# Four joined edits and three-word sorted edges in a graph network's kernel

## The chip, the cores and the metric

The kernel runs on one core of a Trainium2 chip. The metric is the device time of one execution in microseconds, the median of several runs. The profile is one more execution, recorded by the hardware; its engines are PE (TensorE), DVE (VectorE), ACT (ScalarE), POOL (GpSimd) and SP (SyncE, which here only issues DMA).

## The reference

Four graph networks one after the other on 6250 nodes and 106250 edges, with a layer norm, ReLU and a residual around each. The edges come sorted by `dst`.

```python
batch0 = jnp.zeros((6250,), jnp.int32)
h = jnp.maximum(_layernorm(x, axis=-1), 0.0)
x = x + _L0_gnn_ref(h, Wq, Wk, Wv, Wo, edge_index)             # attention per edge, 4 heads
h = jnp.maximum(_layernorm(x, axis=-1), 0.0)
x = x + _L1_gnn_ref(h, edge_index, edge_weight, batch0, ...)   # five GCN layers with graph norm
h = jnp.maximum(_layernorm(x, axis=-1), 0.0)
x = x + _L2_gnn_ref(h, src, dst, ...)                          # the gradient of an energy
h = jnp.maximum(_layernorm(x, axis=-1), 0.0)
x = x + _L3_gnn_ref(h, L3_gnn_W, L3_gnn_b, src, dst)           # mean over neighbours
```

In L1, `gcn` is `segment_sum((h @ W)[s] * coef, t) + b`, five times. L2 takes the gradient of a scalar, with an edge network `U` (three layers, tanh and ReLU) on sums over both ends of each edge, segment sums of its gradient by `src` and by `dst`, and two attention-like passes over all pairs of nodes ("attend" forwards, "back" backwards).

## The kernel before, in words

Nodes are padded to 6400 = 128 partitions x 50 (`NT`), edges to 128 x 832 (`J`); the edges are handled in 26 steps of 32 columns (`CJ`). Sums over edges are done in two ways. **Dense:** the edges are written into a table of 6400 x 8192 words in HBM (`cells_w` with the edge weights, `cells_c` and `cells_t` with counts and their transpose), by 832 puts of POOL for each table (an indirect DMA of 128 elements of one word each, `put`, line 437). `dense_pe` (line 615) then multiplies: for each of 50 tiles of 128 rows (and for gcn a 51st, `HOT`), SP loads 128 x 6400 words (`tiles_sp`, line 604, load at 609) into a tile buffer, and PE does 28 matmuls with 64 features, or 32 with 32 features (line 624). A tile buffer is free when its matmuls are done (`tile_done`); `DENSE` (line 371) gives each pass 3 or 2 buffers. **By runs:** a scan over the edges in sorted order gives running sums, which are written out and fetched back at each node's last edge.

The order of the stages matters here. POOL sorts the edges by `src` (`sort_pool`): SORTED holds one row of four words for each edge (`src`, `dst`, the weight, its place), put from `SDWE`. Between gcn2 and gcn3, ACT reads it back (`cells_act`, line 1138), in its stream right behind the norm of layer 2. DVE works out the cells (`cells_dve`, line 1064) in buffers at 12800 to 18636 of the arena, which is where the third tile buffer would lie, and then POOL does 832 puts into `cells_c` and 832 into `cells_t`, while PE and SP are at gcn3.

"Attend" and "back" take 200 pieces each, of 1600 columns: ACT makes tanh (line 759), exp (761) and square (763); for every fourth piece (`squared_late`) DVE makes the square (776). DVE multiplies twice (772, 778), PE sums (787), SP loads half tiles (815).

The U network (`umlp`, 26 steps): POOL first gathers `a2` for each edge, 52 chunks of 16 fetches; each step then has PE, ACT and DVE work on 32 columns, and stores its gradient as `d_edges` (`DE`). POOL goes on to move `d_edges` into the order by `dst`, as table XD: 52 chunks; for each it loads 16 columns (`load`, line 2117, three stages), and makes 16 puts of 64 words. `load(c + 2)` is issued before the puts of chunk c, and waits until chunk c - 1 has landed, since it takes its buffer. After chunk 16 POOL does the end of `umlp` (one put, 50 fetches). Beside chunks 17 to 51, PE turns the results into features ("H" and "D", line 691, 100 calls each), runs three layers (661), "GK" (673), and the dense pass dh1 on `cells_t` (50 tiles). SP issues all of dh1's tile loads and then those of dsum, for which all puts must have landed.

"dsum" (26 steps) is the segment sum of XD by `dst`: ACT sets the mask in PSUM (line 536) and copies the loaded 64 x 32 words into `DM` by feature (540); DVE scans them (558); ACT copies the result out (545) and stores it. There is one `DM` and one mask.

Of the kernel before, what the change touches and what calls it, by code (L numbers as in the profile page):

```python
# [5 lines left out]
F32, I32, BF16 = mybir.dt.float32, mybir.dt.int32, mybir.dt.bfloat16  # L6
# [69 lines left out]
def build(nc, x_in, src_in, dst_in, src_t_in, w_in, weights_in, vectors_in, out):  # L76
    ctx = ExitStack()
    with ctx:
# [134 lines left out]
        SORTED = dram("sorted", (EP + 2, 4))  # L213
# [26 lines left out]
        SDWE = region(39836, 4 * J)  # L240
# [31 lines left out]
        E4 = region(12800, 4 * (J + 2))  # L272
        EQS, EQD, SUM_C = region(16136, J + 1), region(16970, J + 1), region(17804, J)
        INTS = region(16136, J).bitcast(I32)
# [42 lines left out]
        DM, DOUT = region(41188, 2048), [region(19200, 2048), region(32100, 2048)]  # L317
# [53 lines left out]
        DENSE = [("gcn1", 3, NT + 1), ("gcn2", 3, NT + 1), ("gcn3", 2, NT + 1), ("gcn4", 2, NT + 1), ("gcn5", 2, NT + 1),  # L371
# [377 lines left out]
        def squared_late(b):  # L749

            return b == 3

        def weigh_act(act, name, own):
            for k, b, _, phase, t, h in pieces(name, (0, 1)):
# [7 lines left out]
                if not squared_late(b):  # L762
                    last = act.activation(TANH[b], TANH[b], ACT.Square)  # L763
                last.then_inc(S["weights_made"], 1)

        def weigh_dve(dve, name, phase):
            for k, b, i, _, _, h in pieces(name, (phase,)):
# [7 lines left out]
                if squared_late(b):  # L775
                    dve.tensor_tensor(TANH[b], TANH[b], TANH[b], ALU.mult)
# [175 lines left out]
        def sort_pool(pool):  # L952
            for c in range(J):
                if c % GROUP == 0:
                    pool.wait_ge(S["places_made"], c // GROUP + 3)
                put(pool, SORTED, pos_q[:, GROUP + c:GROUP + c + 1], SDWE[:, 4 * c:4 * c + 4]).then_inc(S["sorted"], 16)

# [106 lines left out]
        def cells_dve(dve):  # L1064
            dve.wait_ge(S["zeroed"], 16 * 2 * NT)
            dve.wait_ge(S["xk_filled"], 16 * 52)
            dve.wait_ge(S["sorted_read"], 16 * 5)
            dve.memset(ONES_J, 1.0)
            dve.memset(LAST_J, 0.0)
            dve.tensor_scalar(INT2, E_I2, PITCH - 1, None, ALU.bitwise_and)  # L1070
            e4 = E4.rearrange("p (j k) -> p j k", k=4)
            now, before = slice(1, J + 2), slice(0, J + 1)
            here = slice(1, J + 1)
            dve.tensor_tensor(EQS, e4[:, now, 0], e4[:, before, 0], ALU.is_equal)
            dve.tensor_tensor(EQD, e4[:, now, 1], e4[:, before, 1], ALU.is_equal)
# [5 lines left out]
            dve.tensor_copy(OS.same[:], EQS[:, 0:J])  # L1081
# [3 lines left out]
            dve.tensor_tensor_scan(SUM_C, EQD[:, 0:J], ONES_J, 0.0, ALU.mult, ALU.add)  # L1085
            dve.tensor_tensor_scan(LEAD, EQD[:, 0:J], LAST_J, 1.0, ALU.mult, ALU.add)
            dve.tensor_scalar(INTS, E_I2, 13, None, ALU.arith_shift_right)
# [5 lines left out]
            dve.tensor_scalar(LAST_J, EQD[:, 1:J + 1], -1.0, 1.0, ALU.mult, ALU.add)  # L1093
            dve.tensor_scalar(DUMP_S, INTS, float(DUMP), None, ALU.add)
# [17 lines left out]
            dve.tensor_tensor(INTS, PICK, DUMP_S, ALU.add)  # L1112
            dve.tensor_tensor(INT2, PICK2, DUMP_D, ALU.add)
            dve.drain()
            dve.tensor_scalar(cell_d, INTS, 13, None, ALU.logical_shift_left)
# [12 lines left out]
            dve.tensor_tensor(INTS, PICK, DUMP_S, ALU.add)  # L1128
            dve.tensor_tensor(INT2, PICK2, DUMP_D, ALU.add)
            dve.drain()  # L1130
            dve.tensor_scalar(cell_s, INTS, 13, None, ALU.logical_shift_left)
            dve.tensor_copy(dst_s, e4[:, here, 1])
            dve.tensor_copy(at_d, e4[:, here, 3])
# [4 lines left out]
        def cells_act(act):  # L1138

            act.wait_ge(S["sorted"], 16 * J)  # L1140
            e4 = E4.rearrange("p (j k) -> p j k", k=4)
# [128 lines left out]
        def _(dve):  # L1270
# [46 lines left out]
            edges = SDWE.rearrange("p (c k) -> p c k", k=4)  # L1317
            for i in range(13):
# [5 lines left out]
                dve.tensor_copy(edges[:, at, 1], bank[2 + i % 2][:, 0:64])  # L1324
                dve.tensor_copy(edges[:, at, 2], bank[2 + i % 2][:, 64:P]).then_inc(S["edges_taken"], 1)
# [4 lines left out]
            dve.tensor_copy(edges[:, :, 3], SDW_I)  # L1330
# [442 lines left out]
        def _(act):  # L1773
# [95 lines left out]
            with act.Fori(0, IT) as it:  # L1869
                for b in range(2):  # L1870
                    prepare_act(act, "dsum", OD, it, b, (DM, 64), MASK, 32, DX[b])
                    act.wait_ge(S[f"stored{b}"], it * 16 + STORED["dsum"])
                    finish_act(act, "dsum", it, b, 64, R[64], DM, DOUT[b])
# [163 lines left out]
        def _(pool):  # L2037
# [95 lines left out]
        def _(sp):  # L2133
# [22 lines left out]
            for r in (0, EP + 1):  # L2156
                sp.dma_start(SORTED[r:r + 1, :], side[0][0:1, 0:4]).then_inc(S["filled"], 16)
# [154 lines left out]
```

## Time and profile before

| | us |
|---|---|
| median of 3 runs (14439.49 to 14526.97) | 14476.57 |
| the profiled execution | 14513.92 |
| its span, first to last instruction | 14512.1 |
| mean granted TensorE clock, share of full speed | 0.635 |

The profile gives busy time by engine, windows over stretches with the same columns, waits with what ended them, a timeline of single instructions, and the DMA queues with packets and bytes. Times on a timeline count from the span's start. "Idle before" is time in which an engine stood before the instruction, with what released it; "issue" means nothing that the profile shows.

### The profile page before, as it was taken

How to read it: one execution, taken by the hardware profiler on the slowest of the kernel's cores; microseconds unless marked ns; L12 is line 12 of the kernel's file. 1: busy time of each engine (PE TensorE's matmuls, PEld its weight loads, DVE VectorE, ACT ScalarE, POOL GpSimd, SP SyncE). 2: the span in 40 equal slices, each digit the busy share in tenths (PEclk: the TensorE clock that was granted, in tenths of full speed). 3: DMA queues.
4: the chain of work that ended last, by engine and by line, in shares of the span. 5: the costliest groups of instructions: out<-in, count | busy, mean ns of one | idle time of the engine just before them, and what ended most of it. 6: DMA issues, size and time to landing. Idle time of an engine off the chain costs nothing.

```text
span 14512.1 us, 89214 instructions
## 1 busy us (share of the span) xinstructions
PE 5658.6 (39%) x33607; PEld 2598.6 (18%) x33607; DVE 4615.9 (32%) x6087; ACT 2849.1 (20%) x2186; POOL 6329.5 (44%) x6251
## 2 busy tenths in 40 slices
PE   0000000046656732222247557644421424306765
PEld 0000000045542210000012112211421411102221
DVE  4565500034430010000000049900842810027970
ACT  0111000000000000000000039900521600147960
POOL 5555577755540067777740000022876776410000
PEclk5555555555557965555568778966655756658887
DMA  5444220067879931111138875567432536734558
GB/s 192 153 172 162 78 43 21 21 220 286 295 285 405 425 110 40 46 37 46 46 145 367 358 271 185 186 257 280 180 127 87 198 103 232 304 122 161 184 190 382
DMA packets 747819, 2685.46 MB, mean 185 GB/s; under 512 B 195960, under 2 KB 405995, under 8 KB 664792
## 3 DMA queue, kind: packets, MB, share of 16 engines
q1 hardware_dynamic: 517666, 2380.87, 42.7%
q0 software_dynamic: 213744, 171.80, 4.8%
q10 hardware_dynamic: 16070, 128.24, 2.2%
q8 instruction: 216, 3.54, 0.1%
q14 instruction: 123, 1.01, 0.0%
HBM read 1913.69 MB, written 766.75 MB: 185 GB/s over the span
## 4 chain that ended last, share of the span: by engine, by line
another core or an unknown queue 34%; DMA 13%; issue 13%; PE 11%; ACT 10%; DVE 8%; ACTq 4%; POOL 4%; DVEq 2%; SPq 0%; POOLq 0%
DMA arena<-cells_w 8%; PE ps L624 5%; ACT arena L761 4%; ACTq L760 4%; POOL arena L434 3%; ACT arena L759 3%; DMA arena<-cells_c 2%; PE ps L939 2%; DMA arena<-cells_t 1%; DVE arena L558 1%; DVE arena L828 1%; PE ps L918 1%; ACT arena L545 1%; PE ps L912 1%
## 5 line engine op out<-in xcount | busy, mean ns | idle before, releaser
L624 PE MATMUL ps<-arena 128*32 128x400 f32 (+2 forms) x12200 | 2607.9, 713 | 3081.3 <-issue 1471.7
L624 PEld LDWEIGHTS ps<-arena 128*32 128x32 f32 (+1 forms) x12200 | 709.3, 153 | 4975.0 <-issue 3096.5
L787 PE MATMUL ps<-arena 128*33 128x400 f32 x6400 | 1235.0, 534 | 552.8 <-DVE arena L778 551.3
L437 POOL DMA_INDIRECT cells_c<-arena x832 | 843.4, 1014 | 1177.3 <-DVEq L202 879.7
L642 DVE COPY carry<-ps 64x128 f32<-64x128 f32 (+1 forms) x5 | 1.5, 295 | 4047.3 <-PE ps L624 4047.3
L437 POOL DMA_INDIRECT sorted<-arena x832 | 806.9, 970 | 569.9 <-DVE arena L900 299.4
L434 POOL DMA_INDIRECT arena<-t_kv,idx x832 | 802.7, 965 | 568.2 <-DMA idx<-in_src 317.7
L437 POOL DMA_INDIRECT cells_t<-arena x832 | 889.6, 1069 | 275.2 <-issue 275.2
L434 POOL DMA_INDIRECT arena<-t_a,arena x832 | 881.3, 1059 | 278.3 <-issue 278.3
L437 POOL DMA_INDIRECT xd<-arena x832 | 881.0, 1059 | 256.1 <-issue 253.4
L437 POOL DMA_INDIRECT cells_w<-arena x832 | 852.4, 1025 | 287.6 <-issue 287.6
L434 POOL DMA_INDIRECT ends_s<-upto_rows_s,last_s x1 | 1.0, 988 | 2034.8 <-DMA upto_rows_s<-upto_s 2034.8
L1213 ACT ACTIVATE norm_cols<-norm_cols 128x1 f32<-128x1 f32 x5 | 1.0, 203 | 4252.0 <-DVE norm_cols L1195 4252.0
L918 PE MATMUL ps<-arena 128*128 128x150 bf16 (+3 forms) x1456 | 219.4, 292 | 1563.9 <-ACT arena L950 893.9
L772 DVE TENSOR_TENSOR arena<-arena 128x1600 f32<-128x1600 f32 x400 | 727.8, 1819 | 100.2 <-ACT arena L763 66.9
L778 DVE SCALAR_TENSOR_TENSOR arena<-arena 128x1600 f32<-128x1600 f32 x400 | 730.1, 1825 | 33.3 <-issue 2.2
L761 ACT ACTIVATE arena<-arena,half 128x1600 f32<-128x1600 f32 x400 | 651.7, 1629 | 27.8 <-issue 0.3
L787 PEld LDWEIGHTS ps<-arena 128*33 128x33 f32 x6400 | 366.5, 117 | 1418.2 <-DVE arena L778 730.3
L842 PE MATMUL ps<-arena 128*128 128x50 bf16 x832 | 72.4, 219 | 1379.2 <-DVE arena L830 933.2
L558 DVE TENSOR_TENSOR_SCAN arena<-ps,arena 128x512 f32<-128x512 f32 (+2 forms) x494 | 591.2, 1261 | 11.1 <-issue 3.7
L950 ACT COPY arena<-ps 128x200 f32<-128x200 f32 x208 | 67.8, 326 | 2345.4 <-remote 1524.5
L763 ACT ACTIVATE arena<-arena 128x1600 f32<-128x1600 f32 x300 | 456.2, 1521 | 0.0
(515 smaller groups left out, 8712.7 us busy)
## 6 DMA issues: line engine op xcount, KB each, us to landing
arena<-cells_w SPq DMA_DIRECT2D x250, 3200.0 KB, 17.2
arena<-cells_c SPq DMA_DIRECT2D x100, 3200.0 KB, 18.2
cells_w<-arena SPq DMA_DIRECT2D x50, 3200.0 KB
cells_c<-arena SPq DMA_DIRECT2D x50, 3200.0 KB
cells_t<-arena SPq DMA_DIRECT2D x50, 3200.0 KB
arena<-cells_c SPq DMA_DIRECT2D x100, 1600.0 KB, 6.6
arena<-cells_t SPq DMA_DIRECT2D x50, 3200.0 KB
arena<-cells_t SPq DMA_DIRECT2D x100, 1600.0 KB, 6.6
```

Of the source, the lines that this page charges most:

```text
L434: return pool.indirect_dma_start(dst, None, table, bass.IndirectOffsetOnAxis(ap=index, axis=0))
L437: return pool.indirect_dma_start(table, bass.IndirectOffsetOnAxis(ap=index, axis=0), source, None)
L558: dve.tensor_tensor_scan(to[:, piece], mask[:, 0:n * CJ], buf[:, piece], 0.0, ALU.mult, ALU.add)
L624: mm = pe.matmul(bank[base + k][g * f:(g + 1) * f, 0:m], rows_of, tile[:, g * width + at:g * width + at + m], start=first, stop=last, skip ...
L759: act.activation(groups_of(TANH[b]), piece_of(OTHER[phase], h), ACT.Tanh, bias=own[:, t:t + 1])
L760: act.drain()
L761: last = act.activation(EXPO[b], TANH[b], ACT.Exp, scale=0.5, bias=half[:])
L763: last = act.activation(TANH[b], TANH[b], ACT.Square)
L772: last = dve.tensor_tensor(groups_of(EXPO[b]), groups_of(EXPO[b]), piece_of(PART[p], h), ALU.mult)
L778: dve.scalar_tensor_tensor(TANH[b], TANH[b], -1.0, EXPO[b], ALU.add, ALU.mult).then_inc(S["weighed"], 1)
L787: last = pe.matmul(bank[4 * kind + 2 * h + c][64 * g:64 * g + 33, 0:400], own[:, t, :], moving[:, at:at + 400], start=t == 0, stop=t == NT ...
L918: return pe.matmul(bank[4][:, a * NT:b * NT].rearrange("p (c h) -> p c h", h=NT), hot_lo[k % 2][:, i * P:(i + 1) * P], hot_hi[k % 2][:, i ...
```

## The change

gcn3, gcn4 and gcn5 get three tile buffers. To make room, SORTED has rows of three words (the weight is left out), and `E3` lies at 22400, in the buffer of the features `FM`, so ACT reads it only when PE has made all of nm3 from `FM`. The loads of `cells_w` get `max_dma_last_dim=NR`, which makes four descriptors of 6400 B of each row of 25600 B. In attend ACT makes every square. POOL's `load(c + 2)` is issued in the middle of chunk c's puts. dsum has two `DM` and two masks; DVE copies half of the features in, ACT the other half.

```diff
-                 ... ("gcn3", 2, NT + 1), ("gcn4", 2, NT + 1), ("gcn5", 2, NT + 1),
+                 ... ("gcn3", 3, NT + 1), ("gcn4", 3, NT + 1), ("gcn5", 3, NT + 1),
...
-                sp.dma_start(TILE[b], source, max_dma_last_dim=4 * NR).then_inc(S[f"tile{b}"], 16)
+                sp.dma_start(TILE[b], source, max_dma_last_dim=NR if table == "w" else 4 * NR).then_inc(S[f"tile{b}"], 16)
...
-        def squared_late(b):
+        def squared_late(name, b):
 
-            return b == 3
+            return name == "back" and b == 3
...
-        SORTED = dram("sorted", (EP + 2, 4))
+        SORTED = dram("sorted", (EP + 2, 3))
-        E4 = region(12800, 4 * (J + 2))
+        E3 = region(22400, 3 * (J + 2))
...
         def cells_act(act):
 
             act.wait_ge(S["sorted"], 16 * J)
+            act.wait_ge(S["fm_made"], STEP["nm3"] + 7)
...
             for c in range(52):
-                if c + 2 < 52:
-                    load(c + 2)
                 pool.wait_ge(S[f"to_give{c % STAGES}"], 16 * (c // STAGES + 1))
                 for j in range(16):
+                    if j == 8 and c + 2 < 52:
+                        load(c + 2)
                     put(pool, XD, at_d[:, 16 * c + j:16 * c + j + 1],
...
-            begin(dve, carry[:, 0:64], MASK)
-            with dve.Fori(0, IT) as it:
-                for b in range(2):
-                    await_prepared(dve, "dsum", it, b)
-                    dve.sem_inc(S[f"free{b}"], 1)
-                    scan(dve, MASK, DM, 64, carry).then_inc(S["scanned"], 1)
-                    dve.drain()
+            begin(dve, carry[:, 0:64], *DMASK)
+            def half_turned(k):
+                dve.wait_ge(S[f"loaded{k % 2}"], LOADED["dsum"] + LOADS["dsum"] * (k // 2 + 1))
+                if k >= 2:
+                    dve.wait_ge(S["dsum_out"], k - 1)
+                dve.tensor_copy(by_feature(DM[k % 2], 32), rows(DX[k % 2], 64).rearrange("p j f -> p f j")[:, 0:32, :])
+            half_turned(0)
+            for k in range(2 * IT):
+                b = k % 2
+                dve.wait_ge(S["prepared"], PREPARED["dsum"] + k + 1)
+                dve.drain()
+                dve.sem_inc(S[f"free{b}"], 1)
+                scan(dve, DMASK[b], DM[b], 64, carry, goes_on=firsts[b][:]).then_inc(S["scanned"], 1)
+                if k + 1 < 2 * IT:
+                    half_turned(k + 1)
+                dve.drain()
...
+            def before_scan_act(k):
+                b = k % 2
+                act.wait_ge(S["scanned"], SCANNED["dsum"] + max(1, k))
+                act.copy(by_feature(DMASK[b], 32)[:, :, 1:CJ],
+                         OD.same[:, k * CJ + 1:(k + 1) * CJ].unsqueeze(1).broadcast_to([P, 32, CJ - 1]))
+                act.copy(firsts[b][:], OD.same[:, k * CJ:k * CJ + 1])
+                act.wait_ge(S[f"loaded{b}"], LOADED["dsum"] + LOADS["dsum"] * (k // 2 + 1))
+                act.copy(by_feature(DM[b], 32, 32), rows(DX[b], 64).rearrange("p j f -> p f j")[:, 32:64, :]).then_inc(S["prepared"], 1)
+            def after_scan_act(k):
+                b = k % 2
+                act.wait_ge(S["scanned"], SCANNED["dsum"] + k + 2)
+                act.wait_ge(S[f"stored{b}"], STORED["dsum"] + 16 * (k // 2))
+                act.copy(rows(DOUT[b], 64), turned(DM[b], 64)).then_inc(S["dsum_out"], 1)
+                act.drain()
+                act.dma_start(by_edge(R[64])[:, step(k), :], rows(DOUT[b], 64)).then_inc(S[f"stored{b}"], 16)
+            before_scan_act(0)
+            before_scan_act(1)
+            for k in range(2 * IT):
+                after_scan_act(k)
+                if k + 2 < 2 * IT:
+                    before_scan_act(k + 2)
```

The rest follows from the three-word rows: `SDE` for `SDWE` (no copy of the weights, 13 fewer on DVE), the temporaries of `cells_dve` moved to other places, and the comparison of a partition's last edge with its successor made by one more operation.

## Rows read from the trace of the kernel before

**Rows 1.** The page's first part: busy time, share of the span, instructions.
```profile
PE 5658.6 (39%) x33607; PEld 2598.6 (18%) x33607; DVE 4615.9 (32%) x6087; ACT 2849.1 (20%) x2186; POOL 6329.5 (44%) x6251
```

**Rows 2.** Windows of gcn2 to gcn5: length, PE, PEld, DVE, ACT, POOL, clock, DMA, GB/s.
```profile
4687.00:5061.00 374.00, 297.18 (x1400) 100.55 (x1396) 0.10 (x1) 0.00 (x0) 0.00 (x0) 0.95 0.99 423
5097.00:5189.00 92.00, 65.82 (x278) 22.02 (x279) 34.43 (x44) 0.00 (x0) 34.59 (x32) 0.87 0.78 286
5189.00:7468.00 2279.00, 627.18 (x814) 126.45 (x813) 0.00 (x0) 0.00 (x0) 1698.41 (x1633) 0.51 0.12 42
7614.00:8054.00 440.00, 325.43 (x1400) 107.79 (x1397) 0.20 (x1) 0.00 (x0) 0.00 (x0) 0.88 0.89 365
8091.00:8509.00 418.00, 224.07 (x1588) 61.81 (x1580) 0.09 (x1) 0.00 (x0) 0.00 (x0) 0.72 0.95 384
```

**Rows 3.** Timeline of PE inside the slow stretch (start, us, instruction, idle before).
```profile
5426.35 0.91 PE L624 MATMUL ps<-arena 128*64 128x452 f32 x1 [1.89 <-issue]
```

**Rows 4.** DMA queue 1 in 4280:4600 and in 8700:9300: packets, MB, share.
```profile
q1 hardware_dynamic: 6042, 137.47, 100.2%
...
q1 hardware_dynamic: 70728, 111.43, 55.0%
```

**Rows 5.** Timeline between gcn2 and gcn3: ACT's read of SORTED, PE's nm3.
```profile
5081.97 0.34 ACTq L1143 DMA_DIRECT2D arena<-sorted  x1
...
5085.07 11.46 PE L673 MATMUL ps<-weights,arena 64*64 64x64 f32 x200 [4.80 <-ACT arena L1215]
```

**Rows 6.** Attend: one window over it, and its squares on ACT (groups of 8560:8980).
```profile
8560.00:9420.00 860.00, 612.17 (x3498) 190.02 (x3500) 788.97 (x461) 825.00 (x538) 0.00 (x0) 0.92 0.57 194
...
L763 ACT ACTIVATE arena<-arena 128x1600 f32<-128x1600 f32 x73 | 111.0, 1520 | 0.0
```

**Rows 7.** Waits of POOL: who waited for what, us in total, times, longest.
```profile
POOL arena L2117 <- DMA xd<-arena: 164.1, 48, 10.5
```

**Rows 8.** Windows over both halves of one chunk of puts into xd.
```profile
11785.20:11796.00 10.80, 2.92 (x40) 2.30 (x40) 1.51 (x2) 0.00 (x0) 8.35 (x9) 0.50 0.24 70
11796.00:11807.70 11.70, 3.45 (x17) 1.66 (x17) 0.00 (x0) 0.00 (x0) 7.79 (x10) 0.50 0.09 27
```

**Rows 9.** Windows over the U network (three) and from its end to the last put.
```profile
10400.00:10605.00 205.00, 97.64 (x525) 84.50 (x525) 175.86 (x174) 129.86 (x105) 165.08 (x140) 0.68 0.55 203
10795.00:11075.00 280.00, 25.28 (x100) 20.83 (x100) 35.20 (x35) 25.07 (x20) 201.21 (x211) 0.50 0.23 68
11212.00:11560.00 348.00, 163.46 (x896) 139.13 (x894) 311.43 (x306) 228.66 (x180) 249.77 (x204) 0.72 0.53 199
11731.00:12583.00 852.00, 366.18 (x2144) 124.25 (x2145) 36.11 (x47) 1.11 (x2) 568.06 (x594) 0.61 0.60 229
```

**Rows 10.** PE's matmuls before dh1 (groups of 11731:12583), and one run of them unhindered.
```profile
L691 PE MATMUL ps<-ident,arena 64*64 64x64 f32 x400 | 46.4, 299 | 182.3 <-issue 182.3
L673 PE MATMUL ps<-folded,arena 64*64 64x32 f32 x200 | 22.0, 285 | 37.6 <-issue 32.8 <-DVE arena L1659 4.8
...
13082.38 6.13 PE L691 MATMUL ps<-ident,arena 64*64 64x64 f32 x156 [0.34 <-issue]
```

**Rows 11.** Timeline of POOL: first put into xd, one beside DVE's work.
```profile
11185.17 1.03 POOL L437 DMA_INDIRECT xd<-arena  x1 [2.65 <-DMA arena<-d_edges]
...
11228.42 4.20 POOL L437 DMA_INDIRECT xd<-arena  x1 [0.30 <-issue]
```

**Rows 12.** Dsum: one window over it, its timeline; DVE's copy of 2048 columns; SP's load.
```profile
12628.00:13007.00 379.00, 3.44 (x24) 0.67 (x16) 130.44 (x104) 215.67 (x102) 0.00 (x0) 0.50 0.37 139
...
12806.48 4.47 DVE L558 TENSOR_TENSOR_SCAN arena<-ps,arena 128x1024 f32<-128x1024 f32 x2
12811.27 3.66 ACT L545 COPY arena<-arena 128x2048 f32<-128x2048 f32 x1 [5.34 <-DVE carry L560]
...
11212.54 1.96 DVE L1627 COPY arena<-arena 128x2048 f32<-128x2048 f32 x1
...
12613.04 33.83 SPq L2264 DMA_DIRECT2D arena<-xd  x4
```

More of the change, by code:

```diff
@@ L239, in build @@
         starts = region(18700, NT)
-        SDWE = region(39836, 4 * J)
+        SDE = region(40668, 3 * J)
         pos_q = region(43164, J + GROUP).bitcast(I32)
@@ L316, in build @@
         DX = [region(37092 + b * 2048, 2048) for b in range(2)]
-        DM, DOUT = region(41188, 2048), [region(19200, 2048), region(32100, 2048)]
+        DM, DOUT = [region(41188, 2048), region(34148, 2048)], [region(19200, 2048), region(32100, 2048)]
+        DMASK = [ps[:, b * 1024:b * 1024 + 32 * CJ] for b in range(2)]
         B33, DHF, GN, YN = region(32100, 33 * NT), region(33750, 1600), region(35428, 33 * NT), region(28850, 33 * NT)
@@ L368, in build @@
             total += n
-        DENSE = [("gcn1", 3, NT + 1), ("gcn2", 3, NT + 1), ("gcn3", 2, NT + 1), ("gcn4", 2, NT + 1), ("gcn5", 2, NT + 1),
+        DENSE = [("gcn1", 3, NT + 1), ("gcn2", 3, NT + 1), ("gcn3", 3, NT + 1), ("gcn4", 3, NT + 1), ("gcn5", 3, NT + 1),
                  ("hsum", 2, NT), ("dh1", 2, NT), ("mean", 3, NT)]
@@ L761, in weigh_act @@
                 last = act.activation(EXPO[b], TANH[b], ACT.Exp, scale=0.5, bias=half[:])
-                if not squared_late(b):
+                if not squared_late(name, b):
                     last = act.activation(TANH[b], TANH[b], ACT.Square)
@@ L955, in sort_pool @@
                     pool.wait_ge(S["places_made"], c // GROUP + 3)
-                put(pool, SORTED, pos_q[:, GROUP + c:GROUP + c + 1], SDWE[:, 4 * c:4 * c + 4]).then_inc(S["sorted"], 16)
+                put(pool, SORTED, pos_q[:, GROUP + c:GROUP + c + 1], SDE[:, 3 * c:3 * c + 3]).then_inc(S["sorted"], 16)
         def network():
@@ L1067, in cells_dve @@
             dve.wait_ge(S["sorted_read"], 16 * 5)
+            apart = sums[:, 8:10]
             dve.memset(ONES_J, 1.0)
@@ L1070, in cells_dve @@
             dve.tensor_scalar(INT2, E_I2, PITCH - 1, None, ALU.bitwise_and)
[L1071 to L1075, printed above, removed]
+            e4 = E3.rearrange("p (j k) -> p j k", k=3)
+            here, before = slice(1, J + 1), slice(0, J)
+            dve.tensor_tensor(EQS, e4[:, here, 0], e4[:, before, 0], ALU.is_equal)
+            dve.tensor_tensor(EQD, e4[:, here, 1], e4[:, before, 1], ALU.is_equal)
+            dve.tensor_tensor(apart, e4[:, J, 0:2], e4[:, J + 1, 0:2], ALU.not_equal)
             dve.tensor_copy(edge_keys[:, 0:1], e4[:, 1, 0:1])
@@ L1080, in cells_dve @@
             dve.drain()
-            dve.tensor_copy(OS.same[:], EQS[:, 0:J])
+            dve.tensor_copy(OS.same[:], EQS)
             dve.tensor_tensor(EQD, EQD, EQS, ALU.mult)
@@ L1127, in cells_dve @@
             dve.drain()
-            dve.tensor_tensor(INTS, PICK, DUMP_S, ALU.add)
+            dve.tensor_tensor(cell_s, PICK, DUMP_S, ALU.add)
             dve.tensor_tensor(INT2, PICK2, DUMP_D, ALU.add)
             dve.drain()
-            dve.tensor_scalar(cell_s, INTS, 13, None, ALU.logical_shift_left)
+            dve.tensor_scalar(cell_s, cell_s, 13, None, ALU.logical_shift_left)
             dve.tensor_copy(dst_s, e4[:, here, 1])
-            dve.tensor_copy(at_d, e4[:, here, 3])
+            dve.tensor_copy(at_d, e4[:, here, 2])
             dve.drain()
@@ L1316, in _ @@
             ready(dve, "digits_made")
-            edges = SDWE.rearrange("p (c k) -> p c k", k=4)
+            edges = SDE.rearrange("p (c k) -> p c k", k=3)
             for i in range(13):
@@ L1323, in _ @@
                 dve.wait_ge(S["edges_turned"], 2 * i + 2)
-                dve.tensor_copy(edges[:, at, 1], bank[2 + i % 2][:, 0:64])
-                dve.tensor_copy(edges[:, at, 2], bank[2 + i % 2][:, 64:P]).then_inc(S["edges_taken"], 1)
+                dve.tensor_copy(edges[:, at, 1], bank[2 + i % 2][:, 0:64]).then_inc(S["edges_taken"], 1)
             dve.drain()
@@ L1329, in _ @@
             dve.tensor_copy(edges[:, :, 0], src_q)
-            dve.tensor_copy(edges[:, :, 3], SDW_I)
+            dve.tensor_copy(edges[:, :, 2], SDW_I)
             dve.wait_ge(S["cols_turned"], 1)
@@ L1868, in _ @@
             sums_act(2 * IT - 1)
[L1869 to L1873, printed above, removed]
+            def before_scan_act(k):
[19 more added lines that the diff above has]
+                    before_scan_act(k + 2)
             weigh_act(act, "back", a_dst)
@@ L2156, in _ @@
             for r in (0, EP + 1):
-                sp.dma_start(SORTED[r:r + 1, :], side[0][0:1, 0:4]).then_inc(S["filled"], 16)
+                sp.dma_start(SORTED[r:r + 1, :], side[0][0:1, 0:3]).then_inc(S["filled"], 16)
             upto_sp(sp, OD)
```

22 lines of the change are left out of this document (11 added, 11 removed).

## The prediction, made before the change was run

> **What bounds the kernel now.** The page first [rows 1]: no engine is busy over half of the span, so what counts is which wait ends last in each stage. The windows over the convolutions come next [rows 2]. The second one, with three tile buffers, takes 374 us for 50 tiles, 7.5 us each, with the DMA engines 99% busy: it is bound by DMA. The fourth and fifth, with two buffers, take 440 and 418 us at 89 and 95% DMA. The third has a stretch of 2279 us in which POOL issues 1633 of its puts and PE only 814 matmuls. Inside it the PE timeline shows one matmul (with its weight load) every 2.80 us, the one before having taken 0.91 [rows 3]. So beside an unbroken stream of POOL puts PE's instructions come at 2.80 us a pair, whatever the tile buffers do: 2279/2.80 = 814.
>
> The same shows in the stage with the U network [rows 9]. From 10795 to 11075, in which POOL fetches with no pause, a step (100 matmuls) takes 280 us, which is 2.80 each again. From 10400 and from 11212, PE does 525 matmuls in 205 us and 896 in 348 us, 0.39 us each. From 11212 POOL pauses at each group of 16 puts: its wait before the load of `d_edges` (line 2117) came 48 times, 164.1 us in all [rows 7]. What a pause is worth to PE is seen at 11785 [rows 8]: in the 10.8 us that begin with it PE does 40 matmuls, in the next 11.7 only 17.
>
> **The change, part by part.** The sum is made against the profiled execution, 14513.9 us.
>
> *Third buffer for gcn3 to gcn5.* At 7.5 us a tile, as in gcn2, gcn4 would take 374 instead of 440 (-66), gcn5 374 instead of 418 (-44; its matmuls are busy 224 of 418 us, so PE doesn't take over). gcn3's slow stretch stays. It holds 814/28 = 29 tiles, so 21 run fast, the first of them with 278 matmuls in 92 us, 9.3 us a tile: 21 x 1.8 = -38. Together -148. Ends -150, and 0 if the DMA has no more to give.
>
> *Four descriptors per row in the loads of `w`.* Rows of 25.6 KB make 6042 packets for 137.47 MB in 320 us at 100% [rows 4], 0.95 us a packet and engine. Packets of 1600 B (the half tiles, 600 us at 55%) come to 0.076 us. A line through both gives 0.017 us per packet and 0.25 us for 6400 B, so a tile would take 8.05 instead of 7.63 us, +0.4. Below is no cost, if a queued packet hides another's overhead; above is the full rate of the 1600 B packets, 338 GB/s, 9.7 us a tile. I take half of the line, +0.2 us for the 220 or so fast tiles of five layers: +44. Ends: 0 and +90 by the line; +460 by the rate of the small packets.
> The Trainium skill (DMA: Bandwidth & Descriptors, Why small descriptors are slow (HBM only)) gives about 3 cycles per packet beside one per 32 B; that is 1.5% of 6400 B, an estimate of +0.1 us a tile, so +22 in place of +44. No row here has packets of 6400 B alone.
>
> *Sorted edges of three words.* Thirteen copies of 64 columns go and one comparison comes: 0. ACT's read of SORTED was issued at 5081.97; now it waits for the last matmul of nm3, 5085.07 + 11.46 = 5096.5 [rows 5]. Behind that wait ACT has only this layer's own work. The vector work on the cells, and POOL's puts, start some 15 to 20 us later. That costs nothing: gcn3's tiles run at the fast pace in the meantime, and POOL's next work waits for a later stage. Ends -5 and +20.
>
> *Squares in attend.* ACT now does all of them. In attend ACT is busy 825 of 860 us for 200 pieces, DVE 789 [rows 6]: ACT is the bound, and it gets 50 squares of 1.52 us: +76. DVE loses as many, but isn't what ends last. Ends +35 (if all of ACT's idle time were usable) and +76.
>
> *dsum.* One step is 14.6 us now (379/26), and all of it a chain [rows 12]: ACT copies 2048 columns out (3.66), sets the mask, copies 2048 in (as long), and idles 5.34 us while DVE scans 4.47. With two DM buffers the scan runs beside ACT, and half of the copy in goes to DVE, where 2048 columns took 1.97 us. The new waits (DVE for the copy out of the other buffer, ACT for the scan) end before their turn if ACT is the longer. ACT per step: 3.66 out, some 1.2 mask and first column, 1.83 in, some 0.8 for drain and issue: 7.5. DVE: 1.0 + 4.5 + 0.8 = 6.3, less. So 26 steps at 7.5 for 14.6, less one step to fill: -170. Ends -120 and -185.
>
> *The load of `d_edges` in the middle of the puts.* By itself it takes away POOL's 164.1 us of waits [rows 7], since the load now stands behind eight puts on POOL's queue, in whose time the chunk before lands, and its data are needed only 24 puts later; its own 0.57 us stays. But these waits are the pauses in which PE moves. After the U network POOL does 35 chunks between 11731 and 12583, 24.3 us each [rows 9]. Without pauses 16 puts at 1.40 us (2279/1633 in gcn3's slow stretch) and the load take some 22.5 us, so the puts end at 11731 + 787 = 12518, 65 us earlier. But in these 787 us PE gets through 787/2.80 = 281 matmuls, where it has 400 + 96 + 200 = 696 [rows 10] to do before the first tile of dh1 (the 96 are three layers of 8 banks, 2 matmuls of 2 passes). 415 are left. PE takes 11.46 us for 200 of them when free [rows 5], and 6.13 for 156 [rows 10]; with DVE's parts between them some 50 us. Only then do dh1's tiles run, 48 before the last load is issued, at 8.2 us (gcn5's 418/51 with two buffers): 394 us. SP issues the first load of dsum behind that last tile, so at 12518 + 7 (the first copies) + 50 + 394 = 12969 instead of 12613 [rows 12]: +356. In the kernel before, all of this fitted under the puts, because of the pauses. The other end: if PE isn't slowed, the first load of dsum moves to the end of the puts, 12480, so -133.
>
> **Sum.** -148 + 44 + 0 + 76 - 170 + 356 = +158: 14672 against the profiled 14513.9. The median of the three runs is 37 lower, so **14635 us**. A measurement of this kernel can tell some 0.5%, 72 us, from no change.
>
> **Rivals.**
> *PE isn't throttled in the puts of `xd` (faster).* For it: those elements have 256 B, not 4, DVE locks and tile loads may pause POOL anyway, and 16 puts in a row don't bring PE down to 2.80 us (17 matmuls in 11.7 us is 0.69 [rows 8]). Against: the pace is still falling there, and the fetches of `a2` move 256 B too and reached 2.80 [rows 9]. It decides if PE stays under 1.2 us a matmul (787/696). Then -133 in place of +356: 14183, less 37 = 14146.
> The Trainium skill (SBUF — State Buffer, SBUF: two separate sides) says that TensorE never waits on anyone, which would make this the result; the trace disagrees at 2.80 us a matmul [rows 3]. Its lock between DVE and GpSimd is seen, a put of 4.20 us beside DVE's work [rows 11].
>
> *PE is throttled in the U network too (slower still).* The steps of 280 us end when POOL's fetches do; the first put comes at 11185 [rows 11], and from 11212 a step takes 348/8.96 = 38.8 us [rows 9]. If the one pause before the first put isn't enough, steps stay at 280 us until chunk 16 is put, at 11185 + 17 x 22.5 = 11568. That is 1.3 steps instead of 9.2: 7.9 x 38.8 = +306. Against: once PE gets ahead DVE is busy nine tenths of the time and stalls POOL [rows 11], and 10400 to 10605 stayed fast without pauses. It gives 14941.
>
> *The smaller descriptors eat what the third buffer gives.* If w loads fall towards 338 GB/s, gcn1 and gcn2 lose 2.2 us a tile and the third buffer shows nothing: up to +400 beyond my term; half of it gives 14835.
>
> **How the numbers follow.** Forecast 0.50, PE not throttled 0.22, throttled in the U network too 0.20, descriptors 0.08. The range takes the forecast with its own ends (14560 to 14720), the slower cases to their prices and the faster one to its price, with the tails beyond left out: 14150 to 14945. Faster by over 0.5%: 0.22 and a part of the forecast in which PE is slowed by half, 0.27. Slower: 0.60. Within: 0.13.
>
> **What would show it.** Windows over gcn4 and gcn5: 380 to 395 us each, with DMA at 99%. Attend: 930 us, ACT 97% busy, no square on DVE. POOL's wait before line 2117's load under 30 us in all. From 11731 on, one matmul of the features every 2.80 us, dh1's first tile load used only after the last put, and the first load of dsum some 350 us later than the last put needs. dsum: 7.5 us between two copies out. Wrong, if dh1's tiles run beside the puts at 20 us or less (then it's the fast rival), if a step of the U network takes 280 us after 11185 (the slow one), or if gcn2 takes more than 400 us (descriptors).

## The result, and the profile after

The changed kernel takes 14751.31 us, the median of 13 runs (14550.09 to 15095.9); the kernel before took 14566.26 us in 13 runs beside them (14439.49 to 14808.91). The ratio is 1.0081, with a 95% interval of 1.0043 to 1.0119: slower, by less than 2%. This ratio leaves out the runs over 1.5% above the fastest of their kernel; the two medians as they stand would give 1.0127. The profiled executions have spans of 14586.5 and 14512.1 us, 74 us apart.

SyncE's timeline gives the stages, since each begins with a load. Of the changed kernel (start, duration of the group of issues, line, what is loaded):

```profile
4241.20 379.73 SPq L609 DMA_DIRECT2D arena<-cells_w  x50
...
4634.52 407.34 SPq L609 DMA_DIRECT2D arena<-cells_w  x50
...
5057.16 2478.37 SPq L609 DMA_DIRECT2D arena<-cells_w  x50
...
7550.83 407.32 SPq L609 DMA_DIRECT2D arena<-cells_w  x50
...
7971.76 402.98 SPq L609 DMA_DIRECT2D arena<-cells_w  x50
...
8448.21 920.80 SPq L815 DMA_DIRECT2D arena<-cells_c  x100
...
9439.32 523.62 SPq L609 DMA_DIRECT2D arena<-cells_c  x50
...
10072.58 0.32 SPq L2277 DMA_DIRECT2D arena<-xk  x1
...
11648.10 0.32 SPq L2282 DMA_DIRECT2D arena<-spill  x1
...
12443.26 434.88 SPq L609 DMA_DIRECT2D arena<-cells_t  x50
...
12878.31 174.05 SPq L2297 DMA_DIRECT2D arena<-xd  x26
...
13218.06 0.80 SPq L2253 DMA_DIRECT2D arena<-row_a_src  x2
```

And the same view of the kernel before:

```profile
4258.15 367.00 SPq L609 DMA_DIRECT2D arena<-cells_w  x50
...
4641.73 398.37 SPq L609 DMA_DIRECT2D arena<-cells_w  x50
...
5053.30 2506.93 SPq L609 DMA_DIRECT2D arena<-cells_w  x50
...
7587.02 447.32 SPq L609 DMA_DIRECT2D arena<-cells_w  x50
...
8061.44 431.53 SPq L609 DMA_DIRECT2D arena<-cells_w  x50
...
8558.64 858.07 SPq L815 DMA_DIRECT2D arena<-cells_c  x100
...
9485.34 512.96 SPq L609 DMA_DIRECT2D arena<-cells_c  x50
...
10110.92 0.32 SPq L2244 DMA_DIRECT2D arena<-xk  x1
...
11732.84 0.32 SPq L2249 DMA_DIRECT2D arena<-spill  x1
...
11902.65 710.22 SPq L609 DMA_DIRECT2D arena<-cells_t  x50
...
13145.12 0.80 SPq L2220 DMA_DIRECT2D arena<-row_a_src  x2
```

Read together, with the first load of dsum of the kernel before at 12613.04 [rows 12]:

| stage, from load to load | before | after | measured | forecast |
|---|---|---|---|---|
| up to gcn1 | 4258.2 | 4241.2 | -17 | 0 |
| gcn1 to gcn5, norms | 4300.5 | 4207.0 | -94 | -104 |
| attend | 926.7 | 991.1 | +64 | +76 |
| hsum and K layers | 625.6 | 633.3 | +8 | 0 |
| U network | 1621.9 | 1575.5 | -46 | 0 |
| its end to the first load of dsum | 880.2 | 1230.2 | +350 | +356 |
| dsum | 532.1 | 339.8 | -192 | -170 |
| back, mean, end | 1367.0 | 1368.4 | +1 | 0 |

The 350 us are the story: all that the change gains elsewhere, it gives back there. Windows of the changed kernel over part of gcn4, over attend and over 50 us behind the U network (columns as in [rows 2]):

```profile
7640.00:7960.00 320.00, 248.62 (x1145) 83.36 (x1144) 0.00 (x0) 0.00 (x0) 0.00 (x0) 0.94 1.02 418
8448.00:9375.00 927.00, 578.01 (x3504) 179.53 (x3504) 720.69 (x414) 896.06 (x588) 0.00 (x0) 0.97 0.54 181
11900.00:11950.00 50.00, 4.61 (x18) 3.19 (x18) 0.00 (x0) 0.00 (x0) 33.72 (x37) 0.50 0.17 52
```

In gcn4 the DMA engines are fully busy (their share is 1.02; with two buffers it was 0.89 [rows 2]). In attend ACT is busy 896 of 927 us, 97%, and is what the stage waits for. In the third window PE does 18 matmuls in 50 us. The granted clock is 0.50 there, the lower of the two levels, but a matmul takes 0.26 us of 2.80, so the clock doesn't set that pace. The timelines of PE and of POOL there show how:

```profile
11899.91 0.26 PE L691 MATMUL ps<-ident,arena 64*64 64x64 f32 x1 [2.54 <-issue]
11902.71 0.26 PE L691 MATMUL ps<-ident,arena 64*64 64x64 f32 x1 [2.54 <-issue]
...
11900.84 0.97 POOL L437 DMA_INDIRECT xd<-arena  x1 [0.41 <-issue]
11902.24 0.97 POOL L437 DMA_INDIRECT xd<-arena  x1 [0.43 <-issue]
```

One matmul of 0.26 us every 2.80 us, while POOL puts one column every 1.40. It is the pace of gcn3's slow stretch [rows 3], at much smaller matmuls; there, at 5426 us, POOL put one every 1.27 us, so PE's interval doesn't follow POOL's. In the kernel before, the first 250 us behind the U network had 90 to 198 matmuls in each 50 us. The last put is issued at 12432.20, and PE is free within 6 us of it (the last line is 70 matmuls in 4 us):

```profile
12435.47 0.26 PE L691 MATMUL ps<-ident,arena 64*64 64x64 f32 x1 [2.54 <-issue]
12436.87 0.26 PE L691 MATMUL ps<-ident,arena 64*64 64x64 f32 x1 [1.14 <-issue]
12438.27 4.00 PE L691 MATMUL ps<-ident,arena 64*64 64x64 f32 x70 [1.14 <-issue]
```

POOL's waits in the changed kernel no longer have the row of [rows 7]; what is left between puts is issue time:

```profile
POOL xd L437 <- issue: 306.7, 831, 1.1
```

The timeline of dsum shows a step of 6.97 us, from 13003.02 to 13009.99, where two copies out of the kernel before lie 14.63 us apart (12796.64 and 12811.27 [rows 12]). ACT copies out (3.69), sets the mask (0.99), and copies half of the features in (1.93), while DVE scans (4.47) and copies its half (1.03):

```profile
13003.02 3.69 ACT L1897 COPY arena<-arena 128x2048 f32<-128x2048 f32 x1
...
13003.69 4.47 DVE L558 TENSOR_TENSOR_SCAN arena<-ps,arena 128x1024 f32<-128x1024 f32 x2
...
13008.16 1.93 ACT L1891 COPY arena<-arena 128x1024 f32<-128x1024 f32 x1
...
13008.36 1.03 DVE L1675 COPY arena<-arena 128x1024 f32<-128x1024 f32 x1
...
13009.99 3.70 ACT L1897 COPY arena<-arena 128x2048 f32<-128x2048 f32 x1
```

### The profile page after: what moved, and what is told of

Same layout as the page of the kernel before. It is cut to its first block, busy times and chain, and to the rows that moved or that the text cites. A ratio compares the mean times of both kernels' runs of the same rounds, so it can differ in the third digit from the quotient of the medians.

```text
span 14586.5 us, 89032 instructions
## 1 busy us (share of the span) xinstructions
PE 5659.8 (39%) x33607; PEld 2602.9 (18%) x33607; DVE 4563.5 (31%) x6053; ACT 2874.6 (20%) x2236; POOL 6354.7 (44%) x6251
## 3 DMA queue, kind: packets, MB, share of 16 engines
q14 instruction: 125, 1.02, 0.0%
## 4 chain that ended last, share of the span: by engine, by line
issue 23%; another core or an unknown queue 20%; PE 16%; DMA 14%; ACT 10%; DVE 7%; ACTq 5%; POOL 4%; DVEq 1%; SPq 0%; POOLq 0%
PE ps L624 10%; DMA arena<-cells_w 9%; ACT arena L761 4%; ACTq L760 4%; ACT arena L759 4%; POOL arena L434 3%; DMA arena<-cells_c 2%; DMA arena<-cells_t 2%; PE ps L939 2%; DVE arena L828 1%; PE ps L918 1%; DVE arena L558 1%; PE ps L912 1%; ACT arena L1835 1%
## 5 line engine op out<-in xcount | busy, mean ns | idle before, releaser
L624 PE MATMUL ps<-arena 128*32 128x400 f32 (+2 forms) x12200 | 2645.8, 704 | 2737.2 <-issue 1595.3
L787 PE MATMUL ps<-arena 128*33 128x400 f32 x6400 | 1187.4, 516 | 663.6 <-DVE arena L778 663.0
L763 ACT ACTIVATE arena<-arena 128x1600 f32<-128x1600 f32 x350 | 532.1, 1520 | 0.0
```

What stands on the lines that cost most here:

```text
L624: mm = pe.matmul(bank[base + k][g * f:(g + 1) * f, 0:m], rows_of, tile[:, g * width + at:g * width + at + m], start=first, stop=last, skip ...
L787: last = pe.matmul(bank[4 * kind + 2 * h + c][64 * g:64 * g + 33, 0:400], own[:, t, :], moving[:, at:at + 400], start=t == 0, stop=t == NT ...
```

## Experiments

The experiments ran on four chips (e1 to e4, e5 to e8, e9 to e11, e12), on which the kernel before has medians of 14934, 14952, 14919 and 14891 us. Ratios and differences of medians are taken on one chip, unless it is said; lengths of stages are taken from SyncE's timeline, as above, and "the stretch" is the one from the end of the U network to the first load of dsum (880 us before, 1230 after).

**e1, the load moved back.** The changed kernel with

```diff
             for c in range(52):
+                if c + 2 < 52:
+                    load(c + 2)
                 pool.wait_ge(S[f"to_give{c % STAGES}"], 16 * (c // STAGES + 1))
                 for j in range(16):
-                    if j == 8 and c + 2 < 52:
-                        load(c + 2)
```

> The changed kernel with one part undone: load(c + 2) stands before the puts of chunk c again. Theory (the pauses of POOL are what PE lives on): the stretch from the end of the U network to the first load of dsum takes about 880 us again in place of 1230, the U network some 46 us more, so a span near 14586 - 350 + 46 = 14282, 0.984 of the kernel before. Rival (the 350 us come from another part, such as the new order of dsum or the smaller descriptors): the stretch stays near 1230 us and the time near 1.008 of the kernel before.

Measured: ratio 0.983 (0.975 to 0.991). The stretch takes 983 us, the first tile load of dh1 comes 244 us after the U network's end (795 in the changed kernel, 170 before). So this one part costs more than the whole loss. POOL's wait before the load is back, 3.1 us each on average over all chunks (3.4 before [rows 7]):

```profile
POOL arena L2150 <- DMA xd<-arena: 149.8, 48, 14.2
```

The stretch isn't 880 us again, and the experiments show why that isn't a shortfall of e1: e11 (below) has the code of the kernel before in this stretch and takes 966 us, and e5 to e8, with the load moved back, take 959 to 977. Those profiles are of other chips, but the code is the same, so 880 us is a low value of a stretch that varies by some 100 us.

**e2, the load alone.** The kernel before with that part of the change and nothing else.

> The kernel before with this part alone: load(c + 2) in the middle of the puts. Theory: the stretch behind the U network goes from 880 to about 1230 us, the U network is some 46 us shorter, so +304 us, 1.021 of the kernel before. Rival (the 350 us come from another part): the puts end earlier and nothing else changes, so -133 us, 0.991.

Measured: median 15203.6 us against 14934.0, 1.8% more (no interval). Its four runs go from 14835 to 15231, the 13 of the kernel before from 14672 to 15163, so the time alone doesn't settle it; the stages do. The stretch takes 1233 us, with dh1's first load 795 us after the U network, as in the changed kernel. So the cost doesn't need the other parts; dsum's 532 us stay as they were. The rival, by which nothing but the end of the puts moves, is out.

**e3, a bare wait.** The changed kernel, and before each chunk of puts:

```diff
+                if c >= 1:
+                    pool.wait_ge(S[f"given{(c - 1) % STAGES}"], 256 * ((c - 1) // STAGES + 1))
```

> The changed kernel, load in the middle as there, but POOL waits at the start of each chunk until all puts of the chunk before have landed: pauses without a load in them. Theory (the pause counts, wherever the load stands): dh1's tiles run beside the puts again, the stretch behind the U network takes 880 to 930 us, the span is 14280 to 14330 us, 0.984 to 0.988 of the kernel before. Rival (the load itself, as it stands on POOL's queue, matters for PE and not the pause): PE stays at 2.80 us a matmul, and the time is that of the changed kernel or some 50 us more, 1.008 to 1.015.

Measured: ratio 1.011 (1.006 to 1.016), the stretch 1176 us, dh1's first load after 505 us. Neither expectation: PE starts well (190 matmuls in the first 50 us, then 70, 35, 25), and falls to 18 in 50 us after 250 us. The waits were there, but short, 2.4 us each on average:

```profile
POOL xd L437 <- DMA xd<-arena: 119.5, 50, 11.1
```

**e12, a long rest.** The question that e3 left open was whether it is the length of the pause or the place of the load. The changed kernel with e3's wait, followed by a tiny transfer that POOL issues and waits for:

```diff
+        def rest(pool, name, n):
+            rests[0] += 1
+            pool.wait_ge(S[name], n)
+            pool.dma_start(breath, vectors_in[0:1, 0:8]).then_inc(S["rested"], 16)
+            pool.wait_ge(S["rested"], 16 * rests[0])
...
+                if c >= 1:
+                    rest(pool, f"given{(c - 1) % STAGES}", 256 * ((c - 1) // STAGES + 1))
```

> The changed kernel as in e3, load in the middle, with the long rest of e6 (some 9 us) in place of e3's bare wait (2.4 us) before each chunk of puts into xd. Theory (the length of the pause decides, not where the load stands): from the end of the U network to dh1's first tile load PE takes 160 to 220 us, as in the kernel before, in place of e3's 505; all of dh1 is done beside the puts, which are longer: 35 chunks of 31.2 us, so that the stretch up to the first load of dsum takes some 1100 us (1176 in e3, 984 in e1). Rival (the place of the load, or its own traffic, matters): dh1's first tile load comes over 450 us after the end of the U network.

Measured: median 14504.27 us against 14890.66 (no interval; 14494 to 14715 against 14528 to 14991). dh1's first load comes 83 us after the U network, the stretch takes 1008 us. The two waits of a rest come to 7.8 us on average over all chunks, but where it counts, before dh1's first load, they are shorter:

```profile
12029.99 0.58 POOL L442 DMA_DIRECT2D breath<-in_vectors  x1 [1.48 <-DMA xd<-arena]
12031.90 1.01 POOL L446 DMA_INDIRECT xd<-arena  x1 [1.33 <-DMA breath<-in_vectors]
```

That is 3.4 us from the end of one put to the start of the next (1.48 + 0.58 + 1.33), once in 16 puts. The same stop in that place is 1.5 us in e3 and 2.4 us (wait and load together) in the kernel before and wherever the load stands before the puts; the changed kernel has none, only 0.9 to 1.3 us around a load in the middle. (In all but the changed kernel and e2 the first stop behind the fetches is longer, 9 to 12 us.)

| POOL's stop in every 16 puts, us | kernels | dh1's first load after the U network, us |
|---|---|---|
| none | changed kernel, e2 | 795, 795 |
| 1.5 | e3 | 505 |
| 2.4 | before, e1, e5, e6, e7, e8, e9, e10, e11 | 170, 244, 314, 270, 252, 219, 265, 245, 216 |
| 2.4, from chunk 16 on only | e4 | 432 |
| 3.4 | e12 | 83 |

With the load in the same place (changed kernel, e3, e12) the length of the stop decides; it explains the order, while the spread at 2.4 us, and e4, say that what came before counts too. A rest also holds a transfer of POOL's own, and no run has a stop of 3.4 us without one. The price is POOL's: its chunks are longer, and now the puts end last (dh1's last tile load is issued at 12535, the last put at 12981).

**e4 and e5, parts undone.** e5 undoes the load, the squares and the descriptors; e4 does too, but keeps the load in the middle for chunks 0 to 15.

> The changed kernel with three parts undone: the load before the puts, a quarter of attend's squares on DVE, whole rows as descriptors for w. Left are the third buffers with the three-word edges, and dsum. Theory: 145 us less in gcn3 to gcn5 and 192 less in dsum, 14175 us, 0.977 of the kernel before. Rival (the gain of dsum or of the buffers is given back behind it, by a later stage that waits for something else): 0.985 or more.

Measured e5: ratio 0.972 (0.966 to 0.978). dsum keeps its gain (343 us), as do gcn3 to gcn5: nothing is given back.

> The changed kernel with load(c + 2) in the middle of the puts for chunks 0 to 15 only, before the puts from chunk 16 on, a quarter of the squares of attend on DVE again, and whole rows as descriptors for w. Theory: the third buffer without the smaller descriptors gives 145 us against the kernel before, dsum 192, the U network without pauses 46 (PE is ahead there and needs none), the pauses from chunk 16 on keep the stretch behind it near 880 us: 14512 - 383 = 14130 us, 0.974. Rival (chunks 0 to 15 need the pauses too, their lack throttles PE late in the U network or the cover under the puts is gone since the U network ends earlier): the 46 us are given back, 0.977 or more.

Measured e4: median 14595.67 us against 14934.0, 0.977 (no interval; 14227 to 14727 against 14672 to 15163). Against e1, attend takes 927 us in place of 991, gcn1, gcn2 and gcn4 384, 411 and 410 in place of 395, 420 and 420: the squares cost 64 us, the descriptors 8 to 11 us a layer. The U network took 1948 us, no less than in e5 (1931), so the 46 us that I gave to its unbroken puts are not seen. The stretch takes 1063 us, some 80 to 100 more than with the load before the puts throughout: dh1's first load comes 432 us after the U network, though POOL's stops are the same 2.4 us from chunk 16 on. So the pauses of chunks 0 to 15 seem to matter, as the rival had it; that rests on one profile, and how they would act behind the U network isn't shown.

**e8, rests beside the U network.** e5, and after every 16 fetches of `a2` the same `rest`, with `keep(c)` ahead of it.

> As e5, and POOL rests some 5 us after every 16 of its 832 fetches beside the U network. Theory (the spread between executions lies in how many steps of the U network take 280 us, and rests keep PE ahead): no step of 200 us or more, 55 us a step while the fetches last, and the U network takes 1400 to 1550 us in every execution, in place of 1576 to 2027 in the profiles so far: 300 us less than e5 where e5 has five slow steps, 50 less where it has two. Rival (the rests are too short, POOL is the bound): steps of 200 us and more stay while the fetches last, which they do 260 us longer: 200 us more than e5.

Measured: ratio 0.966 (0.959 to 0.974), 110 us less than e5 by the medians. No step is longer than 58 us, so the slow steps of 186 to 279 us in e5 come from the unbroken fetches. But the network ends 498 us after its last load, where e5 needs 157:

```profile
11240.10 0.32 SPq L2285 DMA_DIRECT2D arena<-xk  x1
...
11738.33 0.32 SPq L2290 DMA_DIRECT2D arena<-spill  x1
```

The fetches that end it stand behind chunk 16 of the puts, and POOL, now later than PE, comes to them late.

**e6 and e7, rests beside gcn3.** e5, and in the loops of the 1664 puts of counts (e6 every 16, e7 every 32):

```diff
             for c in range(J):
+                if c % 16 == 0 and c:
+                    rest(pool, "cells_c", 16 * c)
                 put(pool, CELLS["c"], cell_d[:, c:c + 1], val_c[:, c:c + 1]).then_inc(S["cells_c"], 16)
```

> As e5, and POOL rests after every 16 of the 1664 puts of counts beside gcn3: it waits for their landing and for one tiny transfer of its own, some 5 us. Theory (a rest lets PE run some 40 matmuls ahead): PE does about 57 matmuls in a chunk of 27 us, so all of gcn3 to gcn5 (4500 matmuls) is through by about 7300 us, the puts by about 8010, and attend starts near 8050 us in place of 8450: 400 us less than e5. Rival (such a rest is too short, as the bare waits of e3 were in part): gcn3 stays at 78 us a tile for most of the puts, the puts end some 500 us later, and attend starts near 8850 us: 400 us more than e5.

Measured e6: 13236.05 us against 14952.43, ratio 0.885 (0.879 to 0.890). gcn3 takes 421 us, in place of 2485 in e5: the full pace, 8.3 us a tile, norm included, beside the puts. Windows over 16 puts and over the rest behind them:

```profile
5299.40:5319.70 20.30, 14.75 (x66) 5.10 (x68) 0.00 (x0) 0.00 (x0) 15.55 (x16) 0.92 1.02 432
5319.70:5339.50 19.80, 15.60 (x72) 5.33 (x70) 0.00 (x0) 0.00 (x0) 0.56 (x1) 0.91 1.00 422
```

PE does 66 matmuls in 20 us **while** POOL puts, and 72 while it rests, both at the pace of a stage without puts. That isn't what I expected, 40 in the rest and 17 beside the puts. The expected gain was 400 us, the measured one 1344. Attend's first load, at 6815 us, now waits for the puts into `cells_c`, the last of which is issued at 6783.

> As e6, with a rest after every 32 puts. Theory: chunks of 50 us with about 75 matmuls, the puts end near 7770 us and gcn5 near 7950: attend starts 450 us earlier than in e5. Rival (too few rests for PE): attend starts within 100 us of e5's or up to 200 later.

Measured e7: ratio 0.963 (0.955 to 0.970), gcn3 2099 us. The rests did almost nothing in it: most stretches of 100 us have 36 matmuls. POOL's timeline of a rest in e6, then of one in e7, and PE's through that of e7:

```profile
5333.28 0.56 POOL L442 DMA_DIRECT2D breath<-in_vectors  x1 [13.69 <-DMA cells_c<-arena]
5339.59 1.01 POOL L446 DMA_INDIRECT cells_c<-arena  x1 [5.74 <-DMA breath<-in_vectors]
```

```profile
6319.81 0.56 POOL L442 DMA_DIRECT2D breath<-in_vectors  x1 [1.44 <-DMA cells_c<-arena]
6321.72 1.01 POOL L446 DMA_INDIRECT cells_c<-arena  x1 [1.35 <-DMA breath<-in_vectors]
```

```profile
6319.55 0.92 PE L633 MATMUL ps<-arena 128*64 128x458 f32 x1 [1.88 <-issue]
6322.35 0.92 PE L633 MATMUL ps<-arena 128*64 128x458 f32 x1 [1.88 <-issue]
6325.15 0.92 PE L633 MATMUL ps<-arena 128*64 128x458 f32 x1 [1.88 <-issue]
```

This rest of e6 takes 20 us from the last put's end (13.69 + 0.56 + 5.74; the average beside `cells_c` is 11), in e7 3.4 (1.44 + 0.56 + 1.35), and PE's pace stays at 2.80 us straight through it. Windows of e7 over the end of its first 32 puts (5202.91 to 5244.50, the rest at 5246.92), and over a place behind a longer rest:

```profile
5230.00:5240.00 10.00, 8.87 (x36) 2.76 (x33) 0.00 (x0) 0.00 (x0) 7.56 (x9) 0.85 0.99 420
5240.00:5250.00 10.00, 5.48 (x8) 1.12 (x9) 0.00 (x0) 0.00 (x0) 5.85 (x7) 0.67 0.18 62
5660.00:5680.00 20.00, 17.47 (x80) 5.85 (x76) 0.00 (x0) 0.00 (x0) 15.12 (x17) 0.91 0.98 411
```

PE keeps its full pace for some 30 puts and falls before the first rest, and with it the DMA share, from 0.99 to 0.18. My reading is that each pace tends to keep itself: with PE fast, tile loads fill the DMA engines, the puts land late and the rest is long; with PE slow there is little traffic and the rest is short. In e9 a rest that fell between gcn3 and gcn4, at a DMA share of 0.02, took 3.3 us too, which fits. It isn't shown as the cause, and the slow pace isn't a trap: after a rest of 9.3 us (at 5650) PE did 80 matmuls in 20 us, and fell again within the 32 puts that followed.

**e9, e10, e11, the best version.** e9 is e6 with rests in the fetches too, `ends_pool` of the U network behind chunk 5 of the puts, and the load before the puts for chunks 6 to 41 only; e10 has 24 puts between rests in `cells_c`. e11 is the kernel before with e6's rests alone.

> As e6, and rests also after every 16 fetches beside the U network; the end of the U network stands behind chunk 5 of the puts into xd instead of 16, and load(c + 2) stands before the puts for chunks 6 to 41 only. Theory: no step of the U network over 70 us; the fetches take 28.7 us a chunk as in e8, the puts begin some 320 us later than e6's 9665 and no longer stall for the U network, so they end about 130 us before e6's 11397: some 13100 us, 0.876 of the kernel before. Rival (with fewer pauses in the puts PE falls behind again after the U network): the stretch from its end to the first load of dsum is over 1150 us, 13300 us or more.

Measured e9: 13023.05 us, ratio 0.8725 (0.867 to 0.878). No step over 58 us, the U network 1556 us. The stretch takes 1110 us, under the rival's 1150, and the puts end last in it.

> As e9, with rests after every 24 instead of 16 puts into cells_c. Theory (a rest gives PE some 40 matmuls, and between 16 and 32 puts lies a smooth fall): gcn3 at some 12 us a tile, gcn5 ends near 6600 us, still before or with the puts, which take 150 us less: 12950 us. Rival (two states: either PE stays ahead or it falls to 2.80 us a matmul, as with 32): gcn3 takes over 1500 us, and the time is 700 us or more above e9.

Measured e10: 12934.78 us, ratio 0.8654 (0.859 to 0.872), the lowest median of all kernels run: 2.0 ms less than the kernel before beside it. Over e9 it gains 88 us by the medians, but its four runs (12848 to 13086) span those of e9 (12972 to 13028). gcn3 takes 474 us, 9.3 a tile, and gcn4 579: 24 puts in a row are still on the fast side, though PE gets slower, and attend's first tile load comes at 6809 us, in e9 at 6828. POOL's puts into `cells_t` end at 8195 in place of 8434 us, and the U network's first load comes 184 us earlier (8472 against 8657), which is about the 178 us between the two profiled executions.

> The kernel before with the rests of e6 alone (every 16 puts of counts), with none of the five parts. Theory (the rests and not the third buffers free gcn3): gcn3 takes some 460 us, as gcn4 and gcn5 do with two buffers, and since POOL's puts then bound the time up to attend, which start at the same time, attend starts within 50 us of e6's: e6 plus the 192 us of dsum, 13430 us, 0.897 of the kernel before. Rival (two buffers are not enough beside puts): gcn3 stays over 1000 us and the time is 14000 us or more.

Measured e11: 13382.82 us, ratio 0.898 (0.893 to 0.903). gcn3, gcn4 and gcn5 take 519, 537 and 663 us with two buffers, and the first tile load of attend comes at 6812 us, in e6 at 6815, as expected. The whole is 147 us more than e6 (across chips); dsum's part alone would be 192. So the rests, not the third buffers, free gcn3.

## Why the prediction was right, and where it was off

It forecast 14635 us, 1.1% more than the kernel before; the ratio of 1.0081 is 0.8% more, and the mechanism is the one that it named. How close the numbers came is partly luck. Between the two profiled executions the sum of +158 us came out as +74: dsum gave 22 more and the squares cost 12 less, and the 46 us of the U network and the 17 before gcn1 are in no term and belong to no part of the change. And the +350 us, 6 from the forecast, stand against the 880 us of one execution; against the 959 to 977 us that this stretch takes in e5 to e8 and e11 it would be some 250 to 270.

- **The load of `d_edges`** (+356): right, and shown. Pauses gone, 2.80 us a matmul, dh1 pushed behind the puts. The pieces fit too: the puts ended with the forecast's distance to the U network (the last one issued at 12432, 784 us after 11648; forecast 787), and the rest of the stretch took 446 us (forecast 7 + 50 + 394; dh1's first matmul starts 44 us after the last put). The stages of e2 show that it acts alone, e1 that undoing it turns the sign. The Trainium skill (SBUF — State Buffer, SBUF: two separate sides) says that PE never waits on anyone; it says so of the ports of SBUF. Matmuls of 0.26 us at intervals of 2.80 show that PE does wait beside POOL's puts, but not that it waits at those ports, so the trace rules out the fast rival and leaves the page open.
- **Not throttled** (the fast rival): out, at 18 matmuls in 50 us. Its argument that 16 puts in a row don't bring PE down was half right: a pause after 16 puts does keep PE up, if it is long enough (e3 against e12). Its price was loose: the 12480 us at which its puts end is worked out from no row.
- **Throttled in the U network too:** out. Within a step or two of the last fetch the steps fall to 38 to 43 us and stay there, with pauses or without (changed kernel, e1, e2, e3).
- **The U network** (0, measured -46) is the term that I took for constant and is not. It took 1576 to 2027 us in the profiles of kernels that don't differ in it (2027 in e1, 1928 in e2, 1931 in e5), by how many of its steps PE spends at 2.80 us a matmul beside the fetches. e4 shows that its part of the change isn't the cause. I take it for the reason why executions of one kernel differ as much as they do, but that is not shown: the profiles of e6 and e11 have four or five slow steps and their runs spread by 0.6 and 0.4%, the profile of e8 has none and its runs spread by 2.5%.
- **Third buffers and descriptors** (-104 together): -94. Both terms held by themselves: without the smaller descriptors gcn1 to gcn5 take 4156 us (e5), 144 less than the kernel before (forecast 148), and with them 4202 to 4207, some 50 more (forecast 44). The DMA queue of the changed kernel in the same stretch of gcn1 as [rows 4]:

```profile
q1 hardware_dynamic: 21518, 133.52, 101.3%
```

  Four descriptors a row give 418 GB/s (133.71 MB of all queues in 320 us) in place of 430, so 7.85 us a tile in place of 7.63. That is +0.22 us; half of my line between the rows was +0.2. (The 0.95 us a packet in that line leaves out some 660 small packets among the 6042, which the prediction doesn't say.) The Trainium skill (DMA: Bandwidth & Descriptors, Why small descriptors are slow (HBM only)) gives an estimate of +0.1; the measurement is about twice that. The descriptors bring nothing here.
- **Squares** (+76): +64. Over the whole stage ACT is busy 919 us in place of 847, so the 50 squares added 71, not 76, and ACT's idle time shrank by 7.
- **dsum** (-170): -192. The step takes 6.97 us, not 7.5: I had put 0.8 us for drain and issue on ACT, where the trace shows 0.43, and 1.2 for mask and first column, where it shows 1.0.
- **Three-word edges** (0): nothing seen in the time. Of the 17 us before gcn1 no part of the change is known to be the cause; in the experiments that stage took 4270 to 4300 us whatever the kernel.

What I missed: I read the 2.80 us beside gcn3 as given ("gcn3's slow stretch stays"), while the same row, with the pauses of [rows 8], was the way to 1300 us (e6 against e5).

## What to carry to other kernels

Where GpSimd issues indirect DMAs one after the other beside TensorE, look at TensorE's pace in the timeline: matmuls at a fixed interval that doesn't depend on their size are a sign that the stream starves it, and the wait whose removal looks free may be what feeds it. Removing a wait on an engine that isn't the bound needs a second look at who runs in that wait. Where it is starved, deliberate rests of GpSimd can be worth far more than a buffer (10% by themselves in e11, where the third buffers gave 144 us, 1%), but try their spacing on the chip, since between 24 and 32 puts lay nearly the whole gain in gcn3 (474 and 2099 us).

## What the runs showed of the hardware

- Beside gcn3, with rests of 9 to 11 us on average between them, PE keeps its pace beside 16 puts in a row (e6, 8.3 us a tile) and nearly so beside 24 (e10, 9.3, and 11.4 in gcn4). It goes at 2.80 us for a weight load and its matmul when the stream is longer, whether the matmul is one of 0.26 or of 0.92 us. The fall takes some 30 puts in e7, and 250 us with stops of 1.5 us every 16 puts in e3. When the stream ends, PE is free within 6 us (changed kernel).
- Stops of 3.4 us keep PE up in e12, after every 16 puts, and don't free it in e7, after every 32; in e7 it was free for a while after a rest of 9.3 us. No run changes the length of the stop and its spacing one at a time beside the same matmuls, so where the limit lies, and whether it moves with the traffic, is open.
- What PE waits for in that time is not in the profile: its rows say "issue". That its instructions come over the same path as POOL's descriptors would fit, but nothing here shows it.
